# Third cross attention of an eight-part layer chain: stacked bf16 scores of one head against fp32 scores of four heads in two row halves

## Chip, cores and metric

One core of a Trainium2 chip runs the whole program. The metric is the device time of one execution in microseconds; before the change it is 3200.51, the median of three runs.

## The reference

Eight stages follow one another on x (8 batches of 256 tokens, 128 channels): four cross attentions with a context of 512 tokens a batch, each followed by a feed-forward part (a local-attention transformer, two mixtures of experts, a causal transformer with experts). The change is in the third cross attention. It computes, for each batch:

- a router score for each token of the normalised x, and the 64 tokens of 256 with the highest scores, kept in their order of rank;
- queries of these 64 tokens (with rotary factors, divided by the root of 8), keys of the 512 context tokens (with rotary factors) and values, for 16 heads of 8 channels;
- for each head softmax(q k^T) v, scores 64 x 512;
- the result, put back at the places of the chosen tokens (zero elsewhere), times the output weights and the router score, added to x.

All of it is fp32.

## The kernel before

The program is a chain of phases; each is a block in which the five engines run their own instruction streams, ordered by semaphores, and ends in a barrier of all engines (class Phase, L290). Buffers of a stage are held by functions such as hold_wide (L148) and hold_pairs (L211). PSUM has eight banks of 512 fp32 columns a partition.

**Selection** (select_phase, L1989). The router scores are compared all with all. DVE makes the matrix sel, 64 slots a token (L2047), PE turns it (16 transposes, L379), and PE and DVE make the queries of all tokens, times their rotary factors (L2020, L2051). POOL clears the stacks meanwhile, two memsets (L431, L432).

**Attention** (chosen_phase, L2059). Batches run in a loop of the engines, heads in an order written out by hand, with softmax work three heads deep. For each batch three pieces are made on PE in one bank, pG: keys (L2085, DVE multiplies them by rotary factors, L2133), chosen queries (L2089, a matmul with sel, copied at L2136) and values (L2093, copied by ACT at L2115). POOL splits keys and queries into three bf16 parts (L600 to L603), and SP copies the parts with 24 DMAs a batch (L585, L588) so that six products of parts of one head lie beneath one another in one stack of rows. The stacks have two buffers, so SP works a batch ahead; batch 0's are waited for.

For each head then: PE scores it with one bf16 matmul, the stacked queries stationary (L624); DVE takes the maximum of each row (L722); ACT takes the exponential with the row sum (L699); PE turns the 64 x 512 probabilities with four transposes (L659); ACT and DVE copy half each out of PSUM (L709, L764); PE weighs the values, four matmuls with 64 probability columns stationary and 8 value columns moving (L645); DVE multiplies by the inverse of the sum (L752, L759). A head's weighing stands two heads behind its transposes in PE's order. After a batch, one matmul with the turned sel puts the 64 rows back at their places (L2100), and ACT copies them out (L2122). POOL also fetches the weights of the next mixture of experts (L2073).

**Finish** (chosen_finish, L2144): 32 records of projections (L2154) and the addition to x.

Two other stages serve as comparison in what follows. The **fourth cross attention** (wide_cross_phase, L2193) has heads of 64 channels: its scores are fp32 matmuls on 64 rows, the two heads of a pair on the lower and the upper half of the rows (L2224), into different banks; it also transposes fp32 probabilities (L2237) and projects keys (L2258), queries (L2269) and values (L2277) as it goes, and it is written out without loops. The **router** of a mixture of experts (route_phase, L1477) runs matmuls with 128 stationary columns and few moving ones. An fp32 matmul leaves two records, a transpose one.

Of the kernel before, what the change touches and what calls it, by code (L numbers as in the profile page):

```python
# [14 lines left out]
P = 128  # L15
# [24 lines left out]
def pieces(n):  # L40
# [10 lines left out]
            ("l2_ropek", SK), ("slot", L2_CAP), ("earlier", QT * S)],  # L51
# [56 lines left out]
class Memory:  # L108


    def __init__(self, nc, ctx):
# [21 lines left out]
        self.sel = sb("sel", [P, TILES, L2_CAP])  # L133
# [51 lines left out]
    def hold_local(self, nc, ctx, tag):  # L185
# [23 lines left out]
        self.pG = ps("pG", [P, 3, 512])  # L209

# [218 lines left out]
def clear_stacks(pool, m):  # L429

    pool.memset(m.kS, 0.0)  # L431
    pool.memset(m.qS, 0.0)  # L432


def prepare(nc, m, name, clear=False):

    with Phase(nc, name + "_prepare") as ph:
        norm = Normalization(ph)
        turned, copied = ph.sem("turned"), ph.sem("copied")

        if clear:
            @ph.block.gpsimd
            def _(pool):
                clear_stacks(pool, m)
# [24 lines left out]
class Attention:  # L469


    def __init__(self, ph, heads, width_, keys, scale=None, q_rows=P, tiles=QT, mask=None):
        self.H, self.dh, self.NK, self.KC, self.scale = heads, width_, keys, keys // P, scale
        self.rows, self.T, self.mask = q_rows, tiles, mask
        self.paired = width_ == WIDE
        self.one_bank = self.paired and keys == S
        self.queries = self.keys = self.values = None
        self.causal = False
        self.mask_by_batch = False
        self.warm = 0  # L480
        self.mask_ready = ph.sem("mask_ready")
        self.head_ready = ph.sem("head_ready")
        self.scored = ph.sem("scored")
        self.topped = ph.sem("topped")
        self.exped = ph.sem("exped")
        self.turned = ph.sem("turned")
        self.low_copied = ph.sem("low_copied")
        self.high_copied = ph.sem("high_copied")
        self.weighed = ph.sem("weighed")
        self.inverted = ph.sem("inverted")  # L490
        self.normed = ph.sem("normed")

    def count(self, b, n, previous=None):

        if isinstance(n, int) and previous is None:
            n = max(n, 0)
        return b * self.H + (n + 1)  # L500

    def others(self, eng, slot, b):

        with eng.Fori(1, self.H // 4) as r:
            for s in range(4):
                slot(b, 4 * r + s, s, 2 * r + s // 2, None)

    def all_batches(self, eng, slot, ready=None, after=None, end=None):

# [35 lines left out]
def nothing(*args):  # L549
    pass  # L550
# [2456 lines left out]
```

## Time and profile before

| | us |
|---|---|
| median of three runs (3199.01 to 3210.37) | 3200.51 |
| the profiled execution, its own time | 3212.59 |
| its span, first to last instruction | 3210.8 |

| engine | busy us | share of the span |
|---|---|---|
| PE | 2549.1 | 79% |
| PE weight loads | 1591.2 | 50% |
| DVE | 1715.4 | 53% |
| ACT | 1345.3 | 42% |
| POOL | 1010.3 | 31% |

The mean granted clock of PE is 0.867 of 2.4 GHz; it has two levels, 1.0 and 0.5. Shares are means over eight very different stages, so the third cross attention is read by itself: by busy time in its stretch, by groups of lines and in order of time.

### The profile page before, as it was taken

Reading aid. Unit: us, or ns where it says so; the run is one execution under the profiler, and the core shown is the slowest. Engines: PE = TensorE matmul, PEld = TensorE weight load, DVE = VectorE, ACT = ScalarE, POOL = GpSimd, SP = SyncE. Lnnn points to the kernel's source line nnn. Section 1 sums busy time; section 2 is a strip of 40 time slices with the busy share of each in tenths; the row PEclk is TensorE's granted clock in tenths of the full one; section 3 lists DMA queues with packets and bytes.
Section 4 is the critical chain, followed back from the end, with each engine's and each line's share of the span. In section 5 each row is a group of like instructions: output and inputs, shape, how many; then the busy total and the mean of one; then the engine's idle time right before and its main releaser. Section 6 shows DMA issues by size and latency. Waiting matters only on the chain. (4 is left out here: it accounts for less than half of the span.)

```text
span 3210.8 us, 51062 instructions
## 1 busy us (share of the span) xinstructions
PE 2549.1 (79%) x16877; PEld 1591.2 (50%) x16910; DVE 1715.4 (53%) x4147; ACT 1345.3 (42%) x3094; POOL 1010.3 (31%) x970
## 2 busy tenths in 40 slices
PE   2954777577549987996399988978999999469698
PEld 1422554255314434663267765644666666335465
DVE  4767664765447754335454454444554555557333
ACT  1642663266306652221143432225665666314222
POOL 1405760774013310000311100005777677245000
PEclk9986998799759998998675568988999999769899
DMA  5610000000033310000110000001000000033000
GB/s 129 81 10 5 1 1 1 0 1 1 1 87 43 42 13 13 0 0 0 59 30 22 16 18 28 0 0 58 1 1 1 1 1 1 1 41 42 1 0 13
DMA packets 65355, 61.62 MB, mean 19 GB/s; under 512 B 17904, under 2 KB 63472, under 8 KB 64400
## 3 DMA queue, kind: packets, MB, share of 16 engines
q1 hardware_dynamic: 58400, 46.07, 8.7%
q0 software_dynamic: 5040, 12.36, 1.1%
q8 instruction: 107, 1.75, 0.2%
q10 hardware_dynamic: 1728, 0.79, 0.2%
q14 instruction: 80, 0.66, 0.1%
HBM read 24.22 MB, written 1.05 MB: 8 GB/s over the span
## 5 line engine op out<-in xcount | busy, mean ns | idle before, releaser
L2216 POOL TENSOR_SCALAR L3x_prob<-L3x_prob,L3x_inverse 128x512 f32<-128x512 f32 x256 | 396.4, 1567 | 182.9 <-DVE L3x_inverse L2394 182.9
L1431 DVE TENSOR_TENSOR W_probT<-W_prob,W_pS 128x512 f32<-128x512 f32 (+1 forms) x232 | 159.4, 687 | 368.7 <-ACT W_prob L1416 368.7
L1416 ACT ACTIVATE W_prob<-W_pS 128x512 f32<-128x512 f32 (+1 forms) x232 | 138.4, 597 | 456.1 <-PE W_pS L1387 456.1
L1397 PEld LDWEIGHTS W_pT<-fw,W_probT 128*128 128x128 f32 (+1 forms) x1856 | 241.8, 191 | 115.9 <-issue 107.4
L1386 PE MATMUL W_pS<-hT,fw 128*128 (+1 forms) x464 | 241.4, 602 | 26.1 <-DVEq L546 26.1
L1397 PE MATMUL W_pT<-fw,W_probT 128*128 128x128 f32 (+1 forms) x1856 | 246.3, 276 | 6.2 <-DVE W_probT L1431 6.2
L2356 DVE CUSTOM_DVE_ANT_0 L3x_prob<-L3x_pS,L3x_mask_now 128x512 f32<-128x512 f32 x256 | 166.0, 686 | 149.0 <-PE L3x_pS L2224 149.0
L1387 PE MATMUL W_pS<-hT,fw 128*128 (+1 forms) x464 | 239.3, 598 | 0.0
L2301 ACT ACTIVATE L3x_prob<-L3x_prob,L3x_row_top 128x512 f32<-128x512 f32 x256 | 183.0, 716 | 72.3 <-DVE L3x_row_top L2356 72.3
L1221 DVE TENSOR_REDUCE L1x_row_top<-L1x_pS 128x2 f32<-128x1024 f32 x128 | 156.6, 1224 | 73.3 <-PE L1x_pS L1037 72.7
L1166 ACT ACTIVATE L1x_prob_by_key<-L1x_pX 128x512 f32<-128x512 f32 x256 | 148.5, 596 | 100.9 <-PE L1x_pX L1044 99.6
L699 ACT ACTIVATE W_prob<-W_pS,W_top 64x512 f32<-64x512 f32 x128 | 87.3, 682 | 149.9 <-DVE W_top L722 149.9
L2237 PE MATMUL L3x_pT<-const,L3x_prob 128*128 128x128 f32 x1024 | 137.9, 278 | 10.3 <-POOL L3x_prob L2216 10.3
L1387 PEld LDWEIGHTS W_pS<-hT,fw 128*128 128x128 f32 (+1 forms) x464 | 87.4, 188 | 114.9 <-issue 114.9
L645 PEld LDWEIGHTS W_pO<-W_v_narrow,W_probT 128*64 128x64 f32 x1024 | 105.9, 198 | 71.9 <-issue 71.9
L2237 PEld LDWEIGHTS L3x_pT<-const,L3x_prob 128*128 128x128 f32 x1024 | 116.1, 142 | 25.2 <-POOL L3x_prob L2216 13.6
L2224 PE MATMUL L3x_pS<-L3x_kT,L3x_qT 64*128 64x512 f32 x512 | 127.8, 617 | 0.0
L2293 PE MATMUL L3x_pO<-L3x_probT,L3x_v 128*64 128x256 f32 x1024 | 127.0, 391 | 0.7 <-ACT L3x_o_turned L2342 0.7
L1836 ACT ACTIVATE L0f_prob<-L0f_prob,L0f_row_top 128x128 f32<-128x128 f32 (+1 forms) x256 | 106.5, 421 | 50.0 <-DVE L0f_row_top L1890 49.8
L659 PE MATMUL W_pT<-const,W_prob 128*128 128x128 f32 x512 | 125.9, 393 | 1.3 <-ACT W_probT L709 0.5
L645 PE MATMUL W_pO<-W_v_narrow,W_probT 128*64 (+1 forms) x1024 | 117.7, 243 | 11.5 <-ACT W_probT L709 7.8
L431 POOL MEMSET W_kT<- 128x8192 bf16 x1 | 6.9, 6930 | 373.1 <-DVE sel L2047 373.1
(372 smaller groups left out, 5517.8 us busy)
## 6 DMA issues: line engine op xcount, KB each, us to landing
W_kT<-W_qk_part SPq DMA_DIRECT2D x108, 64.0 KB
L0x_key_stack<-xw SPq DMA_DIRECT2D x48, 128.0 KB
L1x_key_stack<-xw SPq DMA_DIRECT2D x96, 64.0 KB
L3f_stacks<-L3f_qk_part SPq DMA_DIRECT2D x96, 64.0 KB
fw<-in_f_L3f SPq DMA_DIRECT2D x1, 4483.5 KB, 14.3
fw<-in_f_L1f POOLq DMA_DIRECT2D x1, 4359.0 KB, 13.5
fw<-in_f_L0f POOLq DMA_DIRECT2D x1, 3890.0 KB, 12.7
fw<-in_f_L2f POOLq DMA_DIRECT2D x1, 3460.0 KB, 11.7
```

The lines of the kernel that those rows point to most:

```text
L645: last = pe.matmul(m.pO[0:rows, s, t, 0:a.dh], m.probT[:, s, c, t * P:t * P + rows], v, start=c == 0, stop=c == a.KC - 1)
L1166: act.activation(m.prob[:, n % 8, 2 * half:2 * half + 2, :], m.pX[:, half, :].rearrange("p (c n) -> p c n", n=S), ACT.Exp).then_inc(a.expe ...
L1221: dve.tensor_reduce(m.top[:, g % 3, at:at + 2], m.pS[:, j % 2, :].rearrange("p (t k) -> p t k", k=SK), AX_X, ALU.max, negate=True).then_in ...
L1386: pe.matmul(prod[0:size, s, :], gate(n % PIECES), moving, start=True, stop=True)
L1387: pe.matmul(prod[0:size, 2 + s, :], up(n % PIECES), moving, start=True, stop=True).then_inc(expanded, 1)
L1397: last = pe.matmul(m.pT[:, e % 2, t * C:(t + 1) * C], hidden[0:size, s, t * P:(t + 1) * P], down(i), start=i == 0 and t == 0, stop=i == PI ...
L1416: act.activation(gated[0:size, s, 0:GROUP], prod[0:size, s, :], func, bias=bias).then_inc(activated, 1)
L1431: ins = dve.tensor_tensor(hidden[0:size, s, 0:GROUP], gated[0:size, s, 0:GROUP], prod[0:size, 2 + s, :], ALU.mult)
L2216: pool.tensor_scalar(prob(u, h, t), prob(u, h, t), m.inverse[:, u % 2, h, t:t + 1], None, ALU.mult).then_inc(a.normed, 1)
L2237: last = pe.transpose(m.pT[:, half, (c * QT + t) * P:(c * QT + t + 1) * P], prob(u, h, t)[:, at:at + P], m.k["ident"])
L2301: act.activation(prob(u, h, t), prob(u, h, t), ACT.Exp, scale=-1.0, bias=m.top[:, u % 2, h, t:t + 1], accum_out=m.total[:, u % 2, h, t:t + ...
L2356: dve.tensor_tensor_reduce(prob(u, h, t), m.pS[:, 2 * t + h, :], m.mask_now[:, b % 2, :], -1.0, 3.0e38, ALU.add, ALU.min, accum_out=m.top[ ...
```

## The change

Stacks, splits and stack DMAs go, and the general Attention and Preparation classes with them. The third cross attention gets an order of its own, written out without loops (class Chosen). The chosen queries of two heads now fill the 128 columns of a stationary block: q_block holds, for each of four blocks, the queries of 64 slots twice, each masked to the 8 rows of its own head (own_head). Keys stay fp32 as they are projected. A unit is two such pairs of heads, one on rows 0 to 63 and one on rows 64 to 127, scored by two fp32 matmuls into two banks; there are four units a batch, 32 in all. Maxima, exponentials, transposes and copies then work on 128 partitions, two heads in each. Weighing has the turned probabilities of a pair stationary (128 columns) and 16 value columns moving; half of each product, one head's rows with the other's columns, is not used. The normalising is done once a batch, into o_pair, whose two halves the matmul with sel (now with each slot twice) adds while it puts rows back.

In slot j PE does, in this order: the scores of unit j; one preparation (keys of a batch in slot 4b-4, queries 4b-3, values 4b-2, the putting back in 4b+7); the transposes of unit j-1; the weighing of unit j-2. ACT copies the first half of the transposes of unit j-2, then takes the exponentials of unit j; DVE copies the second half, then takes the maxima of unit j, and normalises a batch in slot 4b+6. The fetch of the next weights is issued by SP instead of POOL; the phases and the barriers are as many as before.

```diff
-            ("l2_ropek", SK), ("slot", L2_CAP), ("earlier", QT * S)],
+            ("l2_ropek", SK), ("own_head", L2_HEADS // 2), ("slot", 2 * L2_CAP), ("earlier", QT * S)],
...
-        self.sel = sb("sel", [P, TILES, L2_CAP])
+        self.sel = sb("sel", [P, TILES, 2 * L2_CAP])
...
+    def hold_chosen(self, nc, ctx, tag):
+        pairs = L2_HEADS // 2
+        self.kT = sb("kT", [P, 2, SK])
+        self.q_block = sb("q_block", [P, 2, pairs // 2, 2 * L2_CAP])
+        self.v = sb("v", [P, 2, KT, C])
+        self.prob = sb("prob", [P, 2, 2, SK])
+        self.probT = sb("probT", [P, 2, 2, SK])
+        self.top = sb("row_top", [P, 2, 2])
+        self.total = sb("row_total", [P, 2, pairs])
+        self.inverse = sb("inverse", [P, pairs])
+        self.o_pair = sb("o_pair", [P, 2, C])
+        self.pS = ps("pS", [P, 4, SK])
+        self.pT = ps("pT", [P, 2, 512])
+        self.pO = ps("pO", [P, 512])
+        self.pG = ps("pG", [P, 512])
...
-        @ph.block.gpsimd
-        def _(pool):
-            pool.wait_ge(picked, 1)
-            clear_stacks(pool, m)
...
-            turn_pe(pe, m, sel, turned, rows=L2_CAP)
+            for g in range(4):
+                for t in range(4):
+                    last = pe.transpose(m.banks[:, g, t * P:(t + 1) * P], sel[:, 4 * g + t, :], m.k["ident"])
+                last.then_inc(turned, 1)
...
-            dve.tensor_tensor(sel, row(w["slot"], TILES), each(m.own[:, :], L2_CAP), ALU.is_equal).then_inc(picked, 1)
-            turn_out_dve(dve, m, selT, turned, copied, rows=L2_CAP)
...
+class Chosen:
+    UNITS = L2_HEADS // 4
+    def __init__(self, ph):
+        self.count = B * self.UNITS
+        self.slots = range(-self.UNITS, self.count + 4)
...
+    def is_unit(self, u):
+        return 0 <= u < self.count
+    def batch_at(self, slot, first):
+        b, late = divmod(slot - first, self.UNITS)
+        return b if late == 0 and 0 <= b < B else None
 def chosen_phase(nc, m, w, sel, selT, fetch):
+    KEYS, QUERIES, VALUES, NORM, SCATTER = -4, -3, -2, 6, 7
+    dh = C // L2_HEADS
     with Phase(nc, "L2x_attend") as ph:
+        a = Chosen(ph)
+        fetch_sync(ph, fetch)
+        G = m.pG
+        pairs = lambda t: t.rearrange("p (j d) -> p j d", d=2 * dh)
         @ph.block.gpsimd
         def _(pool):
+            pool.memset(m.o_pair[:, :, :], 0.0).then_inc(a.blanked, 1)
         @ph.block.tensor
         def _(pe):
+            free = None
+            for j in a.slots:
+                if a.is_unit(j):
+                    b, i = divmod(j, a.UNITS)
+                    if i == 0:
+                        pe.wait_ge(a.taken_k, b + 1)
+                        pe.wait_ge(a.taken_q, b + 1)
+                    if j >= 2:
+                        pe.wait_ge(a.exped, 2 * (j - 1))
+                    for h in range(2):
+                        rows = slice(h * WIDE, (h + 1) * WIDE)
+                        last = pe.matmul(m.pS[:, 2 * (j % 2) + h, :], m.q_block[rows, b % 2, i, :], m.kT[rows, b % 2, :],
+                                         start=True, stop=True)
+                    last.then_inc(a.scored, 1)
+                b = a.batch_at(j, KEYS)
+                if b is not None:
+                    if free is not None:
+                        pe.wait_ge(*free)
+                    pe.matmul(G[:, :], w["wk"], m.ctxT[:, b * SK:(b + 1) * SK], start=True, stop=True).then_inc(a.made_k, 1)
+                    free = (a.taken_k, b + 1)
+                b = a.batch_at(j, QUERIES)
+                if b is not None:
+                    pe.wait_ge(*free)
                     for t in range(QT):
+                        last = pe.matmul(G[:, 0:L2_CAP], m.h[:, b * QT + t, :], sel[:, b * QT + t, 0:L2_CAP], start=t == 0,
+                                         stop=t == QT - 1)
+                    last.then_inc(a.made_q, 1)
+                    free = (a.taken_q, b + 1)
+                b = a.batch_at(j, VALUES)
+                if b is not None:
+                    pe.wait_ge(*free)
                     for t in range(KT):
+                        at = b * SK + t * P
+                        last = pe.matmul(G[:, t * P:(t + 1) * P], m.ctxT[:, at:at + P], w["wv"], start=True, stop=True)
+                    last.then_inc(a.made_v, 1)
+                    free = (a.taken_v, b + 1)
+                b = a.batch_at(j, SCATTER)
+                if b is not None:
+                    pe.wait_ge(*free)
+                    pe.wait_ge(a.normed, b + 1)
+                    pe.matmul(G[:, 0:S], m.o_pair[:, b % 2, :], selT[:, b * S:(b + 1) * S], start=True,
+                              stop=True).then_inc(a.scattered, 1)
+                    free = (a.placed, b + 1)
+                u = j - 1
+                if a.is_unit(u):
+                    for h in range(2):
+                        pe.wait_ge(a.exped, 2 * u + h + 1)
+                        if u > 0:
+                            pe.wait_ge(a.first_copied if h == 0 else a.second_copied, u)
+                        for c in range(KT):
+                            last = pe.transpose(m.pT[:, h, c * P:(c + 1) * P], m.prob[:, u % 2, h, c * P:(c + 1) * P],
+                                                m.k["ident"])
+                        last.then_inc(a.turned, 1)
+                u = j - 2
+                if a.is_unit(u):
+                    b, i = divmod(u, a.UNITS)
+                    pe.wait_ge(a.taken_v, b + 1)
+                    if i == 0 and b > 0:
+                        pe.wait_ge(a.normed, b)
+                    for h in range(2):
+                        pe.wait_ge(a.first_copied if h == 0 else a.second_copied, u + 1)
+                        at = (i + h * a.UNITS) * 2 * dh
+                        for c in range(KT):
+                            last = pe.matmul(m.pO[:, at:at + 2 * dh], m.probT[:, u % 2, h, c * P:(c + 1) * P],
+                                             m.v[:, b % 2, c, at:at + 2 * dh], start=c == 0, stop=c == KT - 1)
+                    last.then_inc(a.weighed, 1)
         @ph.block.scalar
         def _(act):
+            for j in a.slots:
+                u = j - 2
+                if a.is_unit(u):
+                    act.wait_ge(a.turned, 2 * u + 1)
+                    if u >= 2:
+                        act.wait_ge(a.weighed, u - 1)
+                    act.activation(m.probT[:, u % 2, 0, :], m.pT[:, 0, :], ACT.Copy).then_inc(a.first_copied, 1)
+                if a.is_unit(j):
+                    b, i = divmod(j, a.UNITS)
+                    if j >= 2:
+                        act.wait_ge(a.turned, 2 * (j - 1))
+                    if i == 0 and b >= 2:
+                        act.wait_ge(a.inverted, b - 1)
+                    for h in range(2):
+                        act.wait_ge(a.topped, 2 * j + h + 1)
+                        pair = i + h * a.UNITS
+                        act.activation(m.prob[:, j % 2, h, :], m.pS[:, 2 * (j % 2) + h, :], ACT.Exp,
+                                       bias=m.top[:, j % 2, h:h + 1],
+                                       accum_out=m.total[:, b % 2, pair:pair + 1]).then_inc(a.exped, 1)
+                b = a.batch_at(j, VALUES)
+                if b is not None:
+                    act.wait_ge(a.made_v, b + 1)
+                    if b >= 2:
+                        act.wait_ge(a.weighed, a.UNITS * (b - 1))
+                    act.activation(m.v[:, b % 2, :, :], G[:, :].rearrange("p (t c) -> p t c", c=C),
+                                   ACT.Copy).then_inc(a.taken_v, 1)
+                b = a.batch_at(j, SCATTER)
+                if b is not None:
+                    act.wait_ge(a.scattered, b + 1)
+                    act.activation(wide(m.o)[:, b * S:(b + 1) * S], G[:, 0:S], ACT.Copy).then_inc(a.placed, 1)
         @ph.block.vector
         def _(dve):
+            for j in a.slots:
+                u = j - 2
+                if a.is_unit(u):
+                    dve.wait_ge(a.turned, 2 * u + 2)
+                    if u >= 2:
+                        dve.wait_ge(a.weighed, u - 1)
+                    dve.tensor_copy(m.probT[:, u % 2, 1, :], m.pT[:, 1, :]).then_inc(a.second_copied, 1)
+                if a.is_unit(j):
+                    dve.wait_ge(a.scored, j + 1)
+                    if j >= 2:
+                        dve.wait_ge(a.exped, 2 * (j - 1))
+                    for h in range(2):
+                        dve.tensor_reduce(m.top[:, j % 2, h:h + 1], m.pS[:, 2 * (j % 2) + h, :], AX_X, ALU.max,
+                                          negate=True).then_inc(a.topped, 1)
+                b = a.batch_at(j, KEYS)
+                if b is not None:
+                    dve.wait_ge(a.made_k, b + 1)
+                    if b >= 2:
+                        dve.wait_ge(a.scored, a.UNITS * (b - 1))
+                    dve.tensor_tensor(m.kT[:, b % 2, :], G[:, :], w["l2_ropek"], ALU.mult).then_inc(a.taken_k, 1)
+                b = a.batch_at(j, QUERIES)
+                if b is not None:
+                    dve.wait_ge(a.made_q, b + 1)
+                    if b >= 2:
+                        dve.wait_ge(a.scored, a.UNITS * (b - 1))
+                    heads = 2 * a.UNITS
+                    dve.tensor_tensor(m.q_block[:, b % 2, :, :].rearrange("p i (s q) -> p (i s) q", s=2),
+                                      row(G[:, 0:L2_CAP], heads), each(w["own_head"], L2_CAP),
+                                      ALU.mult).then_inc(a.taken_q, 1)
+                b = a.batch_at(j, NORM)
+                if b is not None:
+                    dve.wait_ge(a.exped, 2 * a.UNITS * (b + 1))
+                    if b > 0:
+                        dve.wait_ge(a.normed, b)
+                    dve.reciprocal(m.inverse[:, :], m.total[:, b % 2, :]).then_inc(a.inverted, 1)
+                    dve.wait_ge(a.inverted, b + 1)
+                    dve.wait_ge(a.weighed, a.UNITS * (b + 1))
+                    if b == 0:
+                        dve.wait_ge(a.blanked, 1)
+                    if b >= 2:
+                        dve.wait_ge(a.scattered, b - 1)
+                    for s in range(2):
+                        rows, part = slice(s * L2_CAP, (s + 1) * L2_CAP), slice(s * dh, (s + 1) * dh)
+                        last = dve.tensor_tensor(pairs(m.o_pair[rows, b % 2, :])[:, :, part],
+                                                 pairs(m.pO[rows, 0:C])[:, :, part], each(m.inverse[rows, :], dh),
+                                                 ALU.mult)
+                    last.then_inc(a.normed, 1)
...
+        sel, selT = m.sel[:, :, :], wide(m.xn)
         with ExitStack() as held:
             m.hold_wide(nc, held, "W2")
             xattn_finish(nc, m, "L1x", w, m.x)
-            rest_of(nc, m, weights_x, weights_f)
+            l1_ffn(nc, m, views(m.fw, FW["L1f"]), weights_x("L2x"))
+            w = views(m.xw, XW["L2x"])
+            prepare(nc, m, "L2x")
+            select_phase(nc, m, w, sel, selT)
+        with ExitStack() as held:
+            m.hold_chosen(nc, held, "L2x")
+            chosen_phase(nc, m, w, sel, selT, weights_f("L2f"))
+        with ExitStack() as held:
+            m.hold_wide(nc, held, "W6")
+            chosen_finish(nc, m, w)
+            l2_ffn(nc, m, views(m.fw, FW["L2f"]), weights_x("L3x"))
...
-    chosen_tables = [tile2((l2_rope(S) / np.sqrt(f(8)))[:, by8]), l2_rope(SK).T[by8], rows(np.arange(L2_CAP)),
+    chosen_tables = [tile2(l2_rope(S) / np.sqrt(f(8))), l2_rope(SK).T, part[:, None] // 8 % 8 == np.arange(8)[None], rows(np.tile(np.arange(L2_CAP), 2)),
...
```

## Rows read from the trace of the kernel before

**Rows 1.** The page, its first line.

```profile
span 3210.8 us, 51062 instructions
```

**Rows 2.** Windows: stretch, us; busy us of PE, PEld, DVE, ACT, POOL; PEclk; DMA.

```profile
1590.55:1911.80 321.25, 304.88 (x1760) 227.57 (x1792) 159.93 (x528) 138.34 (x400) 45.07 (x46) 0.60 0.10 22
...
1700.00:1860.00 160.00, 155.01 (x800) 116.63 (x814) 73.18 (x237) 64.71 (x181) 22.98 (x24) 0.50 0.10 22
...
2196.00:2760.00 564.00, 544.78 (x3487) 345.03 (x3488) 292.00 (x822) 353.96 (x816) 397.68 (x262) 0.99 0.00 1
...
1597.00:1614.00 17.00, 15.88 (x149) 11.91 (x151) 12.57 (x45) 10.64 (x34) 3.73 (x5) 1.00 0.19 45
...
1211.40:1215.10 3.70, 3.66 (x16) 3.27 (x16) 1.71 (x5) 3.14 (x8) 0.00 (x0) 0.50 0.00 0
...
1215.30:1218.50 3.20, 1.72 (x16) 1.75 (x16) 0.54 (x1) 1.28 (x1) 0.00 (x0) 1.00 0.02 5
```

**Rows 3.** Timeline of PE, one head of the third cross attention: start, us.

```profile
1710.27 0.63 PE L624 MATMUL W_pS<-W_kT,W_v 128*128 x1
1710.84 1.02 PE L645 MATMUL W_pO<-W_v_narrow,W_probT 128*64 x8
1711.79 1.12 PE L659 MATMUL W_pT<-const,W_prob 128*128 128x128 f32 x4
1712.70 0.63 PE L624 MATMUL W_pS<-W_kT,W_v 128*128 x1
```

**Rows 4.** Timeline, the selection's end and the attention's start.

```profile
1551.90 6.93 POOL L432 MEMSET W_v<- 128x8192 bf16 x1
...
1555.04 2.29 DVE L2051 TENSOR_TENSOR h<-W_pS,xw 128x2048 f32<-128x2048 f32 x1 [5.67 <-PE W_pS L2020]
...
1563.08 2.05 PE L2085 MATMUL W_pG<-ctxT,xw 128*128 128x512 f32 x2 [8.08 <-POOL W_prob L2075]
...
1565.91 1.11 PE L2089 MATMUL W_pG<-sel,W_x_now 128*128 128x64 f32 x4 [0.78 <-DVE W_qT L2133]
...
1567.34 2.08 PE L2093 MATMUL W_pG<-xw,W_ctx_now 128*128 128x128 f32 x8 [0.32 <-DVE W_qT L2136]
```

**Rows 5.** Timeline of PE, the fourth cross attention.

```profile
2401.92 1.12 PE L2258 MATMUL L3x_pG<-ctxT,xw 128*128 128x512 f32 x2
2402.97 1.99 PE L2224 MATMUL L3x_pS<-L3x_kT,L3x_qT 64*128 64x512 f32 x8
2404.89 0.70 PE L2269 MATMUL L3x_pG<-hT,xw 128*128 128x256 f32 x2
2405.43 1.04 PE L2237 MATMUL L3x_pT<-const,L3x_prob 128*128 128x128 f32 x8
2406.30 1.06 PE L2277 MATMUL L3x_pG<-xw,ctxT 128*128 128x128 f32 x8
```

**Rows 6.** Timeline of PE, the router before the first mixture of experts, two stretches.

```profile
1216.78 1.59 PE L1477 MATMUL W_pG<-fw,hT 128*128 128x7 f32 x13 [1.66 <-PEq L310]
...
1219.17 2.92 PE L1477 MATMUL W_pG<-fw,hT 128*128 128x7 f32 x13
```

**Rows 7.** Groups by line, 1590.55 to 1911.80: busy us, mean ns, idle before.

```profile
L722 DVE TENSOR_REDUCE W_top<-W_pS 64x1 f32<-64x512 f32 x128 | 87.1, 681 | 50.9 <-DMA key_mask<-mask_part 25.5 <-PE W_pS L624 22.8 <-issue 2.3
```

**Rows 8.** Timeline of ACT and DVE, the fourth cross attention's start.

```profile
2189.26 0.72 ACT L2301 ACTIVATE L3x_prob<-L3x_prob,L3x_row_top 128x512 f32<-128x512 f32 x1 [0.40 <-DVE L3x_row_top L2356]
...
2189.99 0.70 ACT L2301 ACTIVATE L3x_prob<-L3x_prob,L3x_row_top 128x512 f32<-128x512 f32 x1
...
2197.64 0.69 DVE L2363 COPY L3x_probT<-L3x_pT 128x512 f32<-128x512 f32 x1 [1.06 <-PE L3x_pT L2237]
```

**Rows 9.** Timeline, the attention's last copy and the finish.

```profile
1911.42 0.38 ACT L2122 ACTIVATE o<-W_pS 128x256 f32<-128x256 f32 x1 [3.60 <-PE W_pS L2100]
...
1912.66 6.51 PE L2154 MATMUL W_pS<-xw,o 128*128 128x128 f32 x32 [1.28 <-PEq L310]
```

**Rows 10.** DMA issues: KB each, us to landing.

```profile
fw<-in_f_L2f POOLq DMA_DIRECT2D x1, 3460.0 KB, 11.7
```

More of the change, by code:

```diff
@@ L426, in _, with prepare @@
         sp.wait_ge(fetched, 16)
[L429 to L435, printed above, removed]
+def prepare(nc, m, name):
     with Phase(nc, name + "_prepare") as ph:
@@ L466, in _ @@
                 last.then_inc(turned, 1)
[L469 to L508, printed above, removed]
-        def batch(b, previous):
-            if ready is not None:
-                ready(b)
-            for i in range(self.H if self.H == 8 else 4):
-                slot(b, i, i % 4, i // 2, previous)
-                if after is not None:
-                    after(b, i, previous)
-            if self.H > 8:
-                self.others(eng, slot, b)
-        batch(0, None)
-        with eng.Fori(0, B - 1) as b:
-            batch(b + 1, b)
-        for i in range(self.H, self.H + 3):
-            slot(B - 1, i, i % 4, i // 2, None)
-        if end is not None:
-            end()
-    def has(self, i, back, previous):
-        return not isinstance(i, int) or (i - back < self.H and (i >= back or previous is not None))
-    def head(self, b, i, back, previous):
-        return (previous, i - back + self.H) if isinstance(i, int) and i < back else (b, i - back)
 def opened(eng, *sems, by=1):
@@ L546, in opened @@
         eng.sem_inc(s, by)
-def nothing(*args):
-    pass
-def queries_slot(pool, m, a, before=nothing, more=nothing):
-    nq = a.T * a.rows
-    def slot(b, i, place, j, previous):
-        if place % 2 == 0 and a.has(i, 0, previous):
-            before(b, j)
-            pool.wait_ge(a.scored, a.count(b, i - 2, previous))
-            pool.tensor_tensor(m.q_head[:, place:place + 2, 0:nq], a.queries(b, j).broadcast_to([P, 2, nq]),
-                               each(a.scale[:, 0:2], nq), ALU.mult).then_inc(a.head_ready, 2)
-            more(b, place, j)
-    return slot
@@ L2868, in build, with l1_ffn @@
         store_phase(nc, m, out)
[L2871 to L2872 removed]
+def l1_ffn(nc, m, w, fetch):
     prepare(nc, m, "L1f")
@@ L2888, in rest_of @@
     moe_phase(nc, m, "L2f", m.x, [laid_side_by_side(w, L2F_HID)(e) for e in range(1 + L2F_EXPERTS)],
-              [n for _, n in pieces(L2F_HID)], ACT.Silu, [None, *range(L2F_EXPERTS)],
-              fetch=weights_x("L3x"))
+              [n for _, n in pieces(L2F_HID)], ACT.Silu, [None, *range(L2F_EXPERTS)], fetch=fetch)
 def kernel(**inputs):
```

315 lines of the change are left out of this document (18 added, 297 removed).

## The prediction

> **What bounds it now.** I read the page first: the span of the profiled execution is 3210.8 us [rows 1] against its own time of 3212.59, and the row of clock tenths dips to 5 and 6 where the third cross attention runs. Then busy time by stretch. The eight batches, from the first score at 1590.55 to the last copy's end at 1911.80, take 321.25 us, in which PE is busy 304.9 us, DVE 159.9 and ACT 138.3 [rows 2]. So PE bounds it, but not at full speed: from 1700 to 1860 PE is busy 155 of 160 us at a granted clock of 0.50 (1.2 GHz), while the fourth cross attention (2196 to 2760) holds 0.99 (2.4 GHz) with PE equally full [rows 2]. Last the timeline of one head: score at 1710.27, eight weighing records (1.02 us), four transposes (1.12), next score at 1712.70, so 2.43 us a head [rows 3]; at that pace 128 heads would take 311 us. Only early on, 1597 to 1614, was the full clock granted [rows 2].
>
> Ahead of that lie 31.7 us more, since the selection ends at 1558.83 [rows 4]: the stage is 352.97 us in all. The keys of batch 0 start at 1563.08 and the values end near 1569.4 [rows 4]; the 21 us up to 1590.55 go into splitting in three bf16 parts on POOL and 24 stack DMAs on SP, one behind the other.
>
> **What goes.** The splits and copies on POOL, 216 stack DMAs on SP, and their wait ahead of batch 0. The two clearing memsets in the selection end at 1558.83; the DVE multiply beside them ends at 1557.33 [rows 4]. The compare that makes the selection matrix writes 2048 columns a partition instead of 1024; a 2048-column DVE pass takes 2.29 us [rows 4], so half of it is new, 1.1 on DVE's path. The selection then ends at 1558.4, a gain of 0.4 us; without the memset as cover the 1.1 is a plain cost. The turning of the selection keeps its 16 transposes.
>
> **One unit (two pairs, four heads), on PE, at the full clock.** There are 32.
> - Scores: two fp32 matmuls, two records each, 512 columns, on 64 rows each. The fourth attention does this: eight records from 2402.97 to the next line at 2404.89, 1.92 us [rows 5]. Each key projection of two records of the same width takes 1.05 there, so eight in a row would be some 3.4; the two halves do run at once. Four records: two steps of 0.43 plus 0.21 for entering and leaving, 1.07.
> - Transposes: eight, 0.87 (2405.43 to 2406.30) [rows 5].
> - Weighing: eight matmuls with 128 probability columns stationary and 16 value columns moving, 16 records. Nearest row: the router, 13 records of 7 columns in 1.59 us, a last one of 0.25 off, 0.111 each; in its slow stretch 13 in 2.92, 0.213 each [rows 6]. 16 make 1.78.
> - Two changes of group at about 0.1 (scatter-sized matmul: 0.54 start to start for 0.43 of columns [rows 5]): 0.2.
>
> Sum 3.92; 32 units 125.4 us. **Four preparations a batch** on PE: keys 1.05, queries four records 0.54, values eight 0.96 (0.87 and a change), scatter 0.54 [rows 5]: 3.1, eight batches 24.8.
>
> DVE and ACT beside it, per unit: two maxima of 0.68 [rows 7], one copy of 0.69, two exponentials at 0.73 start to start, one copy of at most 0.69 [rows 8], and about 0.5 for a batch's share: under 2.7 each against PE's 4.7. The reads are of 128 partitions where the old rows have 64; that the fourth attention's 128x512 exponential takes 0.72 [rows 8] says that this costs nothing.
>
> **Waits that it adds.** The transposes of unit j-1 stand behind unit j's scores and wait for exponentials and copies: 0.1 + 0.69 + 0.1 + 1.5 + 0.6 (values copy, one unit in four) + 0.69 + 0.1 = 3.8 us after the scores of j-1 end. In that time PE has a preparation, transposes and weighing of earlier units and the next scores, 4.7 to 5.5: hidden. Not hidden: the first weighing of a batch waits until the batch before is normalised, since pO is single. The normalising (a reciprocal and two multiplies of 64 columns, each under the 0.38 of a 256-column copy [rows 9]; I take 0.8 with handovers) runs behind two maxima: 0.1 + 1.36 + 0.8 + 0.1 = 2.4 us after the scores, when PE has values and transposes for 1.8. Behind this wait on PE stand the next scores. 0.6 each, seven times: 4.2, between 0 and 8.
>
> **Ends.** Start-up, by the gap ahead of the finish (1911.80 to 1912.66 [rows 9]): 0.9. Batch 0 at the half clock: keys 2.05, DVE 0.69, queries 1.11, DVE 0.69, values 2.08 [rows 4, 8], with handovers 6.8; 2.55 of it is in the preparations already, so 4.25. About 7 us after that at half clock cost 3.5; the old stage lost the full clock that it had at 1597 to 1614 [rows 2], so some dips here too, as much again: 7 in all (0 to 25). After the last weighing: normalising 1.0, copy of 0.38 [rows 9], waits of the last two units 1.0: 2.4. POOL's one memset (256 columns) is over long before the first normalising. The weight fetch leaves POOL's queue for SP's; it lands in 11.7 us [rows 10] inside a stage of 169, and nothing on SP stands behind it. This attention's weights grow from 1984 to 2056 columns a partition; they are fetched during the mixture of experts ahead, from 1231.6 on, some 270 us before they are needed.
>
> Stage: 0.9 + 4.25 + 7 + 125.4 + 24.8 + 4.2 + 2.4 = 169.0 us, against 352.97, and 0.4 from the selection: 184.4. The finish (6.51 us of projections, mostly slow [rows 9]) may run with the full clock left over: 0 to 1.7, I take 1. **Gain 185 us.** Off 3212.6 this is 3027.6; that execution is 12 above the median of the three runs, 3200.51, so 3015 for the median.
>
> **Rivals.**
> - *The clock stays at half.* The old stage is proof that a full PE can be held at 0.50 [rows 2], and the new one has weighing with few columns too (the router fell from 0.111 to 0.213 a record while it ran without a pause [rows 6]). Then scores 1.92, transposes 1.74, weighing 3.41, changes 0.2: 7.27, 32 times 232.6; preparations 45 less batch 0's 4.4, start 0.9 + 6.8, tail 3.5: 284.4, a gain of 69, so 3132. Against it: the fourth attention, of the same parts but for the weighing, holds 0.99 [rows 2], and in the new order PE waits for less, while the old stage, once it had the full clock, waited for each head's exponential (PE busy 15.9 of 17 us even so). What do transposes do to the clock? PE did nothing but 16 of them from 1211.4 to 1215.1 at 0.50, and the next stretch was granted 1.00 [rows 2]. The Trainium skill, "TensorE: Matmul & The Clock Gate", Part 4 (PE-mode transpose), says that the full clock does not engage for transposes, which don't count as activity in the same way; by that rule the transposes, a fifth of a unit, would pull towards this rival and its 3132. The trace does not agree with it. Chance of this rival: 11%.
> - *The two score matmuls run one after the other*, so that the change doesn't do what it says: 0.86 a unit, +27, 3042. The fourth attention's row [rows 5] has the same two halves and banks: 5%.
> - *The chain over DVE and ACT binds*: 3.8 us plus handovers that I price too low; once it passes 5, a unit follows it. One us a unit is +32, 3047. 6%.
> - *No overlap.* If one wait ties a unit to the one before, everything runs in turn, PE idles half the time and the clock falls: scores 1.92, maxima 0.9, exponentials 1.6, transposes 1.84, copy 0.79, weighing 3.41, preparations 1.4: 11.9 us, 32 times 380, with ends 386: 32 slower, 3233. It decides from 10.9 us a unit. Against it: each wait names a unit one or two back, and every buffer between engines is double but pO, pT and pG. 3%.
>
> **Numbers.** The forecast has 75%, the rivals 11, 5, 6 and 3. The predicted time is the forecast's, 3015. Lower end: no changes of group (6.4), no waits for the normalising (4.2), full clock after batch 0's preparation (7), no tail (2.4): 2995. Upper end: serial scores or the chain, 3047, or dips of 25 us, with a few us of unpriced waits: 3055. This leaves out the half clock, the slow side and some tails of the forecast. Half a per cent (16 us) is about what a measurement of this kernel can tell from no change: all cases but the last are faster by more, 97%; of the last I give 2 to slower, 1 to same.
>
> **What would show it.** Right: the stage near 169 us with a granted clock above 0.9; scores of a unit in four overlapping records; weighing 16 records in about 1.8 us; PE busy over 90%, DVE and ACT near half; SP with no stack DMAs. Wrong: 0.50 in the middle of the stage (half clock); four score records at 0.43 steps one by one (serial); PE idle ahead of the transposes with ACT's or DVE's copy as releaser (chain); first scores waiting for the exponentials (no overlap).

## The result, and the profile after

The changed kernel takes 3026.64 us, the median of four runs (3025.31 to 3031.72); the ratio to the kernel before is 0.9459, with a 95% interval of 0.9418 to 0.9500. The forecast was 3015 in a range of 2995 to 3055. The profiled execution took 3025.31 us, 187.3 less than the profiled one of before; from the sum, 185 had been expected. A fourth run of the kernel before, taken with these, was 3241.60 us, and over all thirteen on record it took 3191.99 to 3243.78: a single execution of it says less than one of the changed kernel.

The page's row of clock tenths before, then the first line and that row after. The third cross attention is in the 20th to 24th digit before (6, 7, 5, 5, 6) and in the 21st to 23rd after (7, 9, 8).

```profile
PEclk9986998799759998998675568988999999769899
```

```profile
span 3023.5 us, 46226 instructions
...
PEclk7986898789976999899879889979999999589899
```

Busy time by stretch (columns as in [rows 2]): the preparation of batch 0, a stretch out of the middle, the end, and the whole attention.

```profile
1561.46:1568.20 6.74, 5.14 (x14) 3.21 (x14) 1.38 (x2) 0.00 (x0) 0.31 (x1) 0.50 0.88 333
...
1586.00:1605.00 19.00, 18.92 (x138) 14.94 (x137) 9.90 (x18) 8.94 (x23) 0.00 (x0) 1.00 0.00 1
...
1700.00:1723.69 23.69, 21.42 (x98) 18.32 (x96) 5.95 (x13) 5.13 (x13) 0.00 (x0) 0.58 0.00 1
1561.46:1723.69 162.23, 157.90 (x1024) 122.12 (x1024) 76.88 (x136) 69.64 (x177) 0.31 (x1) 0.91 0.06 23
```

PE is busy 18.92 of 19 us at 1.00 (2.4 GHz), where [rows 2] had 0.50 for the same engine, just as full. DVE and ACT are half busy. From 1700 on the clock averages 0.58.

The timeline of PE over one batch. It answers to [rows 3] (one head, 2.43 us) and [rows 5].

```profile
1600.72 1.13 PE L1734 MATMUL L2x_pS<-L2x_kT,L2x_q_block 64*128 64x512 f32 x4
1601.78 1.13 PE L1741 MATMUL L2x_pG<-ctxT,xw 128*128 128x512 f32 x2
1602.74 1.04 PE L1773 MATMUL L2x_pT<-const,L2x_prob 128*128 128x128 f32 x8
1603.62 1.86 PE L1786 MATMUL L2x_pO<-L2x_v,L2x_probT 128*128 128x16 f32 x16
1605.40 1.13 PE L1734 MATMUL L2x_pS<-L2x_kT,L2x_q_block 64*128 64x512 f32 x4
1606.46 0.66 PE L1747 MATMUL L2x_pG<-sel,h 128*128 128x64 f32 x4
1606.96 1.05 PE L1773 MATMUL L2x_pT<-const,L2x_prob 128*128 128x128 f32 x8
...
1610.69 1.16 PE L1756 MATMUL L2x_pG<-xw,ctxT 128*128 128x128 f32 x8
1611.68 1.04 PE L1773 MATMUL L2x_pT<-const,L2x_prob 128*128 128x128 f32 x8
1612.79 1.93 PE L1786 MATMUL L2x_pO<-L2x_v,L2x_probT 128*128 128x16 f32 x16
...
1615.71 0.70 PE L1763 MATMUL L2x_pG<-xn,L2x_o_pair 128*128 128x256 f32 x2
1616.25 1.04 PE L1773 MATMUL L2x_pT<-const,L2x_prob 128*128 128x128 f32 x8
...
1618.91 1.13 PE L1734 MATMUL L2x_pS<-L2x_kT,L2x_q_block 64*128 64x512 f32 x4
```

From start to next start: scores 1.06, transposes 0.88, weighing 1.78, and between them the four preparations with 0.96, 0.50, 0.99 and 0.54. A batch is 18.19 us. The wait for the normalising stands at 1612.56: the transposes begin at 1611.68 and take 0.88, the weighing begins at 1612.79, 0.23 late. DVE's normalising multiplies end at 1612.70.

The timeline at the end of the selection, the start and the end of the attention.

```profile
1558.45 2.29 DVE L1674 TENSOR_TENSOR h<-W_pS,xw 128x2048 f32<-128x2048 f32 x1 [3.93 <-PE W_pS L1643]
...
1568.23 2.08 PE L1734 MATMUL L2x_pS<-L2x_kT,L2x_q_block 64*128 64x512 f32 x4
...
1700.27 1.09 PE L1773 MATMUL L2x_pT<-const,L2x_prob 128*128 128x128 f32 x8
1702.51 2.35 PE L1786 MATMUL L2x_pO<-L2x_v,L2x_probT 128*128 128x16 f32 x16 [1.14 <-issue]
1704.79 2.08 PE L1734 MATMUL L2x_pS<-L2x_kT,L2x_q_block 64*128 64x512 f32 x4
...
1723.30 0.39 ACT L1821 ACTIVATE o<-L2x_pG 128x256 f32<-128x256 f32 x1 [8.78 <-PE L2x_pG L1763]
...
1724.51 5.35 PE L1884 MATMUL W_pS<-xw,o 128*128 128x128 f32 x32 [1.25 <-PEq L333]
```

The selection ends at 1560.74 and the last copy at 1723.69: the stage is 162.95 us, against 352.97 before. In the last batch no preparation stands ahead of the first weighing, and PE idles 1.14 us there. The trace puts this down to "issue"; the normalising multiplies on DVE run from 1701.95 to 1702.41, and the weighing starts 0.1 behind them, so it is the wait for the normalising. In the middle of that weighing the clock falls: the scores at 1704.79 take 2.08 us instead of 1.13. The finish takes 5.35 us, against 6.51 [rows 9].

Two small things beside it. The selection ended 1.9 us later than before although it began 4.1 later, so it took 2.2 us less. And the norms, transposes and router behind the finish gave 2.5 us back; PE was busy 10.64 us there at a clock of 0.55, against 9.02 at 0.64.

### The profile page after: what moved, and what is told of

It is laid out like the page before. It is cut to its first block and busy times, and to the rows that moved or that the text cites. A ratio compares the mean times of both kernels' runs of the same rounds, so it can differ in the third digit from the quotient of the medians.

```text
span 3023.5 us, 46226 instructions
## 1 busy us (share of the span) xinstructions
PE 2394.9 (79%) x16127; PEld 1479.8 (49%) x16128; DVE 1631.5 (54%) x3753; ACT 1275.0 (42%) x2869; POOL 941.1 (31%) x913
## 5 line engine op out<-in xcount | busy, mean ns | idle before, releaser
L2093 DVE COPY L3x_probT<-L3x_pT 128x512 f32<-128x512 f32 x128 | 88.5, 692 | 39.2 <-PE L3x_pT L1967 39.0
L2446 ACT ACTIVATE L3f_prob_by_key<-L3f_pX 128x512 f32<-128x512 f32 x96 | 53.9, 595 | 117.8 <-PE L3f_pX L2320 115.1
L671 PE MATMUL L1x_pS<-L1x_key_stack,L1x_query_stack 51*128 51x512 bf16 x256 | 99.0, 415 | 0.0
## 6 DMA issues: line engine op xcount, KB each, us to landing
fw<-in_f_L2f SPq DMA_DIRECT2D x1, 3460.0 KB, 10.8
```

## The experiments

"Stage" is always the stretch from the end of the selection to the end of the attention's last copy, in the profiled execution. e1 to e7 and e9 are one execution each, on several chips; what lies outside the stage took 2857.9 to 2868.7 us in the traces of all eleven kernels, so the stages are compared and not the whole times.

| kernel | stage, us | time of the profiled execution, us |
|---|---|---|
| before | 352.97 | 3212.59 |
| changed | 162.95 | 3025.31 |
| e1, before with four matmuls a head | 277.73 | 3141.18 |
| e2, scores on one half of the rows | 269.14 | 3134.66 |
| e3, last batch apart | 154.40 | 3018.45 |
| e4, no lag | 335.31 | 3196.76 |
| e5, wait filled with a key projection | 156.91 | 3015.32 |
| e6, wait filled with transposes | 156.92 | 3014.82 |
| e7, scores on all rows | 175.10 | 3042.97 |
| e8, last batch apart, banks for batch 0 | 152.18 | 3010.68 |
| e9, half of the selection turned | 162.94 | 3031.65 |

### Is it the clock, or the number of instructions?

e1, the old kernel with work added that nothing uses:

```diff
         a = Attention(ph, L2_HEADS, C // L2_HEADS, SK, q_rows=L2_CAP, tiles=1)
+        a.warm = 4
```

> The kernel before, with four matmuls of 128 bf16 columns added behind each head of the third cross attention (their result is not used). Theory: most of the gain of the change is the clock. A head took 1.42 us at the full clock (1596.98 to 1603.33 and on) and 2.43 at half; the four add 0.31 us at the full clock, as the 512-column bf16 score does. If they keep the clock up, the attention takes 31.7 + 128 x 1.75 = 256 us instead of 353, and the whole about 3105. Rival: the old order cannot hold the full clock, whatever is added, and the gain came from the fewer and wider instructions: granted clock near 0.5 to 0.6, a head 2.8 to 2.9 us, the attention about 400 us, the whole about 3250.

Busy time by stretch in e1, then the timeline of PE over one head:

```profile
1635.49:1840.29 204.80, 195.90 (x1966) 157.59 (x1993) 137.89 (x453) 110.05 (x343) 35.14 (x37) 1.00 0.13 30
```

```profile
1700.37 0.38 PE L624 MATMUL W_pS<-W_kT,W_v 128*128 x1
...
1701.74 0.39 PE L675 MATMUL W_pS<-onesb 128*128 128x128 bf16 x4
1701.96 0.38 PE L624 MATMUL W_pS<-W_kT,W_v 128*128 x1
```

More work made the old stage 75 us shorter: the clock stayed at 1.00 from 1635 on, and a head took 1.59 us with the four matmuls (0.22 of it). The 256 us that I had expected left out the preparations of the batches, about 3 us each, their waits, and a stretch from 1625 to 1636 that ran at 0.53. So the rival falls: with this work added the old order holds the full clock. Without the four matmuls' 128 x 0.22 = 28 us the old order at the full clock would be near 250 us, an estimate. Of the 190 us that the stage lost, some 103 are by this estimate the clock, 24 the shorter start (31.7 to 7.5 us), and about 63 the fewer and wider instructions; no run checks this split.

### Do the two halves work at once?

e2 puts both score matmuls on the first 64 rows, e7 on all 128:

```diff
-                        rows = slice(h * WIDE, (h + 1) * WIDE)
+                        rows = slice(0, WIDE)       # e2
+                        rows = slice(0, P)          # e7
```

> The changed kernel, but both score matmuls of a unit read the 64 rows of the first half, so the second pair's scores are those of the first pair (the second pair of every unit is left out). Theory: the two halves of the rows work at once, and on the same half they cannot: scores 1.06 to 1.92 us a unit, 32 x 0.86 = 27.5 us more in the stage, which goes from 163 to about 190, clock still near 1.00. Rival: the four records are bound by something both have in common (the moving columns, the banks they write), so nothing changes: stage 163, within 2 us.

The timeline of PE in e2, then busy time by stretch:

```profile
1757.59 1.98 PE L1734 MATMUL L2x_pS<-L2x_kT,L2x_q_block 64*128 64x512 f32 x4
1759.50 0.70 PE L1763 MATMUL L2x_pG<-xn,L2x_o_pair 128*128 128x256 f32 x2
```

```profile
1568.40:1721.00 152.60, 152.60 (x572) 106.23 (x572) 45.60 (x78) 42.36 (x104) 0.00 (x0) 0.62 0.02 8
1721.00:1755.00 34.00, 34.00 (x105) 23.33 (x104) 9.07 (x16) 7.46 (x20) 0.00 (x0) 0.50 0.00 0
1755.15:1775.60 20.45, 20.45 (x122) 14.75 (x121) 8.03 (x13) 7.09 (x19) 0.00 (x0) 1.00 0.00 0
```

The scores do take 1.91 us at the full clock, 0.85 more, as the theory had it, so the two halves do work at once. But the stage grew by 106 us, not by 27.5: PE is busy without a pause, and yet the granted clock is 0.62, then 0.50, and 1.00 for the 20 us in which the score row stands. e7 was made to part the direct cost from the clock.

> The changed kernel, with both score matmuls of a unit on all 128 rows, one behind the other (each then adds the scores of both pairs, so the scores are not the reference's). With both on one half of 64 rows the stage grew by 106 us where 27.5 had been expected, and the clock went up and down. Theory: the direct cost is the 27.5 us, and the rest came with the clock, which falls when half of the rows lie still; on all rows the scores take as long, but the clock holds: stage about 190, granted clock near 1.00. Rival: two score matmuls in a row delay the maxima, and the waits that follow let the clock fall; then the stage is about 269 again. A third: the records take longer on all rows; the score row shows it.

Busy time by stretch in e7, then the timeline of PE:

```profile
1574.80:1735.20 160.40, 157.35 (x997) 121.52 (x995) 74.87 (x132) 67.28 (x174) 0.00 (x0) 1.00 0.00 1
```

```profile
1604.19 1.96 PE L1734 MATMUL L2x_pS<-L2x_kT,L2x_q_block 128*128 128x512 f32 x4
1605.99 0.60 PE L1763 MATMUL L2x_pG<-xn,L2x_o_pair 128*128 128x256 f32 x2
1606.42 1.04 PE L1773 MATMUL L2x_pT<-const,L2x_prob 128*128 128x128 f32 x8
1607.30 1.86 PE L1786 MATMUL L2x_pO<-L2x_v,L2x_probT 128*128 128x16 f32 x16
1609.00 1.96 PE L1734 MATMUL L2x_pS<-L2x_kT,L2x_q_block 128*128 128x512 f32 x4
```

On all rows the clock holds 1.00, so the theory stands, on one execution of each: what e2 lost beyond the direct cost, some 79 us, went with the clock. On all rows the direct cost is smaller than 27.5, though. The stage is 175.1; set beside e5 and e6 (further down), whose clock held about as long, that is 18.2 more. The scores take 1.80 to the next start against 1.06, but the weighing ahead of them only 1.70 against 1.78, and the scatter behind them 0.43 against 0.54: 0.55 a unit, 17.6 in 32. So what stands ahead of and behind 64-row scores takes about 0.1 us more each, and beside scores on all rows it does not. The Trainium skill, "TensorEngine Tiling (Array Packing)", Key Properties, says that a change of the tiling mode drains TensorE; the 0.1 us on each side of the 64-row scores agrees with it.

### Does the order hide the chain over DVE and ACT?

```diff
-                u = j - 1
+                u = j
                 if a.is_unit(u):          # PE, transposes
```

> The changed kernel, with the transposes of a unit directly behind its own scores on PE instead of one unit later. Theory: the order written out hides the chain over DVE and ACT. Without the lag PE waits in each unit for two maxima, two exponentials and a copy, about 0.1 + 0.68 + 0.1 + 1.5 + 0.6 = 3.0 us, less what a preparation covers (0.75 a unit): 2.2 us or more. At the full clock that is 32 x 2.2 = 70 us more (stage about 235); with so much idle the clock falls too, and a unit takes 7.3 + 2.2 at half, preparations 5.6 a batch: about 350 us. I expect the second. Rival: the lag is worth little, since PE has other work in its queue: stage under 185.

Busy time by stretch in e4, then the timeline of PE:

```profile
1581.40:1893.10 311.70, 259.22 (x968) 196.89 (x966) 68.42 (x124) 61.94 (x160) 0.00 (x0) 0.50 0.00 1
```

```profile
1709.45 2.08 PE L1734 MATMUL L2x_pS<-L2x_kT,L2x_q_block 64*128 64x512 f32 x4
...
1714.72 1.94 PE L1773 MATMUL L2x_pT<-const,L2x_prob 128*128 128x128 f32 x8 [2.04 <-ACT L2x_probT L1798]
...
1719.82 2.08 PE L1734 MATMUL L2x_pS<-L2x_kT,L2x_q_block 64*128 64x512 f32 x4
```

PE waits 2.04 us for ACT's copy in this unit, which takes 10.37 us at half clock; 311.7 us of the stage run at 0.50. The stage is 335.31 us, near the 350 expected. One step of lag is worth 172 us here: 52 us are PE's idle time, the rest is the clock. So the rivals "chain" and "no overlap" were real dangers, and what kept them away was the lag.

### What is left: the end and the start

e3 takes the wait of the last batch away, e5 and e6 leave it and fill it:

```diff
-                    if i == 0 and b > 0:
+                    if i == 0 and 0 < b < B - 1:
                         pe.wait_ge(a.normed, b)
+                    if i == 0 and b == B - 1:
+                        pe.wait_ge(*free)
...
-                            last = pe.matmul(m.pO[:, at:at + 2 * dh], m.probT[:, u % 2, h, c * P:(c + 1) * P],
+                            last = pe.matmul(out(b)[:, at:at + 2 * dh], m.probT[:, u % 2, h, c * P:(c + 1) * P],
```

(out(b) is G for the last batch and pO for the others; the last two scatters go into pO's bank instead of G), and in e5

```diff
+                    if i == 0 and b == B - 1:
+                        pe.wait_ge(*free)
+                        pe.matmul(G[:, :], w["wk"], m.ctxT[:, 0:SK], start=True, stop=True)
                     if i == 0 and b > 0:
                         pe.wait_ge(a.normed, b)
```

(in e6 eight transposes of ctxT into G stand in place of this matmul).

> The changed kernel, with the last batch's weighing in the bank of the preparations, which is free by then, so that its first weighing does not wait for the normalising of the batch before (PE idle 1.14 us ahead of it, and the clock fell to 0.50 at 1703.85, inside the gap's stretch). Theory: that gap let the clock fall. Without it the clock holds until the last scores are done, some 5 us later or more, so the stage is 1.1 us (the gap) plus 3 to 8 us shorter: 154 to 159. Rival: the clock falls because the last units have no preparations beside them; then it falls at the same place, and the stage is 1 us shorter only: 162.

> The changed kernel, with one more key projection (512 columns, 0.96 us, its result not used) on PE ahead of the last batch's first weighing, in the 1.14 us in which PE waits for the normalising. Theory: the clock fell because PE sat idle there; filled, it holds as it did with the last batch apart: the fall comes some 7 us later, and the stage is near 155 us, although nothing is waited for less. Rival: only the shorter way helps (no wait, PE's queue further ahead); with the filler the clock falls at the same place and the stage stays at 163.

> As the filled wait, but with eight transposes of constant data (0.87 us) instead of the key projection. By the traces so far (16 transposes alone ahead of a granted clock of 1.00 in the kernel before) transposes are work like other work to the clock: the same 155 us as with the key projection, within 1 us. Rival, after the rule of the Trainium skill (TensorE: Matmul & The Clock Gate, Part 4), by which transposes do not count as activity in the same way: the clock falls as in the changed kernel, stage 163.

The timeline of PE in e3, then in e5, in e6, and at the same place in e7:

```profile
1706.29 1.13 PE L1736 MATMUL L2x_pS<-L2x_kT,L2x_q_block 64*128 64x512 f32 x4
...
1711.51 4.43 PE L1790 MATMUL L2x_pG<-L2x_v,L2x_probT 128*128 128x16 f32 x32
```

```profile
1701.50 1.02 PE L1782 MATMUL L2x_pG<-ctxT,xw 128*128 128x512 f32 x2
1702.76 1.96 PE L1789 MATMUL L2x_pO<-L2x_v,L2x_probT 128*128 128x16 f32 x16 [0.23 <-DVE L2x_o_pair L1871]
1704.64 1.13 PE L1734 MATMUL L2x_pS<-L2x_kT,L2x_q_block 64*128 64x512 f32 x4
```

```profile
1700.83 1.04 PE L1783 MATMUL L2x_pG<-const,ctxT 128*128 128x128 f32 x8
...
1703.97 1.13 PE L1734 MATMUL L2x_pS<-L2x_kT,L2x_q_block 64*128 64x512 f32 x4
```

```profile
1722.55 1.04 PE L1773 MATMUL L2x_pT<-const,L2x_prob 128*128 128x128 f32 x8
1724.87 1.93 PE L1786 MATMUL L2x_pO<-L2x_v,L2x_probT 128*128 128x16 f32 x16 [1.28 <-issue]
```

In e3, e5 and e6 the last scores take 1.13 us, at the full clock; it falls only in the last 32 weighing records. e5 waits as long as the changed kernel does, and is 6.0 us shorter: in this order the clock goes with the idle PE, and with the gap filled the thin units of the last batch do not lose it. e6 gives the same to 0.01 us. By the rule of the Trainium skill, "TensorE: Matmul & The Clock Gate", Part 4 (PE-mode transpose), that the expectation tells, e6 should have lost the clock; these runs do not agree with it.

But the gap alone is not enough. In e7 PE idles 1.28 us at the same place with no filler, and the granted clock stays 1.00 until 1735.2, 10 us behind it, where the changed kernel's fell 1.3 us behind it; what differs there is the scores, on all rows and 1.80 us a unit instead of 1.06. How much work around a gap keeps the clock was not measured.

e8 adds to e3 that the preparations of batch 0 go to three score banks:

```diff
+        into = lambda b, n: G if b else m.pS[:, n, :]
...
-                    pe.wait_ge(*free)
+                    if b:
+                        pe.wait_ge(*free)
...
-                    pe.matmul(G[:, :], w["wk"],
+                    pe.matmul(into(b, 0)[:, :], w["wk"],
```

(queries and values in the same way, and their readers).

> The kernel with the last batch apart, and the preparations of batch 0 into three of the score banks, which are empty then, so that queries and values do not wait for the copies of keys and queries (0.78 us each). Theory: the first scores come 1.5 us sooner, and the stage is 154.4 - 1.5 = 153 us, the whole about 3016 to 3018. Rival: the sooner start shifts the moment at which the clock rises (it rose 2.5 us after the first scores began) and the 1.5 us are lost or doubled: stage 151 to 155.

The timeline of PE in e8:

```profile
1560.62 2.05 PE L1744 MATMUL L2x_pS<-ctxT,xw 128*128 128x512 f32 x2 [3.08 <-PEq L333]
...
1565.15 1.74 PE L1737 MATMUL L2x_pS<-L2x_kT,L2x_q_block 64*128 64x512 f32 x4
```

The first scores stand 4.53 us behind the first record, against 6.74 in the changed kernel: 2.2 us sooner, where the two waits had promised 1.5, and the clock rose before these scores were done. The stage is 152.18, 2.2 shorter than e3, within the rival's span and not on the theory's number, and the median of four runs 3014.34 us (3010.68 to 3015.59), all below the lowest of the changed kernel's four (3025.31). The two were not run side by side, so no interval stands for this pair; the stages differ by 10.8 us, the medians by 12.3. The ratio to the kernel before is 0.9378 (0.9294 to 0.9462).

### Why is the selection 2.2 us shorter?

1.5 us were the memset, less 1.06 for the longer comparison. The other 1.7 came from the query projections behind the turned selection: 32 records in 3.84 us instead of 5.57. e9 turns 64 slots as before:

```diff
-                    last = pe.transpose(m.banks[:, g, t * P:(t + 1) * P], sel[:, 4 * g + t, :], m.k["ident"])
+                    last = pe.transpose(m.banks[0:L2_CAP, g, t * P:(t + 1) * P], sel[:, 4 * g + t, 0:L2_CAP], m.k["ident"])
```

> The changed kernel, with the selection turned for the first 64 slots only, as before the change (the second 64 rows of the turned selection are left out, so the second pair's results go nowhere useful). From the start of the selection's comparison to the start of the multiply that rotates the queries the kernel before took 11.29 us (11.37 in the run with added matmuls); the eight runs with 128 slots took 10.65 to 10.68, although the comparison is 1.06 us longer, since the 32 query projections behind the transposes took 3.84 us instead of 5.57. Theory: 16 transposes of 128 columns bring the full clock forward, 16 of 64 columns do not; with 64 the projections take 5.5 us again and the stretch 12.3 us. Rival: it is the place of the stretch in time, or the longer comparison ahead of it, that sets the clock, and the stretch stays at 10.7 us.

The timeline of PE in e9:

```profile
1552.37 3.62 PE L1638 MATMUL W_pS<-const,sel 128*64 128x128 f32 x16 [32.00 <-DVE sel L1670]
...
1556.77 3.84 PE L1643 MATMUL W_pS<-xw,hT 128*128 128x128 f32 x32 [0.78 <-DVE xn L415]
```

My theory falls: with 64 columns the projections still take 3.84 us. The longer comparison shifts the stretch in time, and that may be what the clock answered to; this was not tried further and stays open. The stage, 162.94 us, repeats the changed kernel's to 0.01, the fall of the clock at its end included.

## Why the prediction was right, and where its terms were off

- **What bounds it, and that the clock would come up**: right. The rival of half clock had 11%; the stretch from 1570.7 to 1703.9 runs at 1.00. e1 shows that the old stage was held back by its clock, as the reading of [rows 2] had it. One part of that reading was wrong: the full clock was not granted only from 1597 to 1614. It came back, for 14 us at 0.99 in the row below and near 1635 and 1880 too; a mean of 0.60 over 321 us could not come from 17 us at 1.00.

```profile
1662.00:1676.00 14.00, 12.88 (x116) 10.17 (x118) 9.28 (x32) 8.01 (x24) 5.75 (x6) 0.99 0.10 23
```

- **The unit**, 3.92 us: measured 3.73. Scores (1.07, measured 1.06), transposes (0.87, 0.88) and weighing (1.78, 1.78) came out by their rows; the router's 0.111 a record [rows 6] was the right neighbour. The two changes of group (0.2) were counted twice: e7 shows that only the 64-row groups cost a change, and the 1.07 and the neighbours' own rows already held that. This is the term that was mis-sized, by 6.1 us over 32 units.
- **Preparations**, 3.1 a batch: measured 2.99, 0.9 us less over eight batches.
- **Start**, 7.7 us from the selection to the first scores: 7.49; half of the 0.2 less is counted with the preparations.
- **Chain over DVE and ACT** hidden: right, PE is busy 157.9 of 162.2 us; e4 shows that without the lag it would not be.
- **Waits for the normalising**, seven times 0.6: measured 0.23 six times and 1.14 once, 2.5 instead of 4.2. The step took every batch to have values and transposes beside it; the last one has no values.
- **Half clock**, 7 us in two parts of 3.5: the first was about 1.3 (first scores 2.01 us to the next start instead of 1.06, the keys behind them 1.28 instead of 0.96). The second was about 9: so much less would the records from 1702.51 on take at the durations that they have in the middle of the attention. It came at the end, not in the middle, and that it hangs on the wait there (e5) was not seen. 3.4 too little. One of the two parts was drawn from the reading of 1597 to 1614, which was wrong.
- **Selection and finish**: 0.4 and 1 us expected, 2.2 and 1.2 measured, with 2.5 given back behind the finish.
- **The rivals**: scores one behind the other were priced at 0.86 a unit and 3042. e2 measures 0.85 a unit, but 3134.66, for the clock, which that rival had left out. That e7, one behind the other on all rows, took 3042.97 is luck: its stage is only 18.2 us longer than e5's, and the rest of its execution 9.5. No overlap was to take 11.9 us a unit and 3233; e4 has 10.37 and 3196.76.
- **The stage** was to be 169.0 and is 162.95. The terms differ by -6.1 (units), -0.9 (preparations), -0.1 (start), -1.7 (waits), +3.4 (clock) and -0.1 (tail): -5.5 of -6.05. The clock term stood against the others and hid over a third of their error.
- **From the profile to the median**: the execution before lay 12 us above its median, and I took the 12 off again. The changed kernel's profiled execution lies 1.3 below its median. So 3027.6 for an execution was near (3025.31), and 3015 for the median was 12 too low. That step failed: single executions of the old kernel spread over 52 us (3191.99 to 3243.78), those of the changed one over 6, and an offset of one execution of the first says nothing of the second. Only one trace of the old kernel is kept, so where its 12 us lay stays open. The 185 us of gain against 187.3 are in part luck too: the stage lost 6 us more than the sum had, the selection 1.8 more, but it began 4.1 later and 2.5 came back behind the finish.

## What to carry to other kernels

Read the granted clock beside the busy share: a full engine at 0.50 may gain more from work that keeps it dense than from having less of it, and an edit that gives half of the array nothing to do can cost several times its direct price (e2: 106 us, of which some 27 were direct). Where an order is written out, look at the first and the last round, in which the filler of the middle is missing; a wait of 1.1 us there took six more with it. Put work into such a gap; here a key projection and eight transposes whose results nothing uses did equally well.

## What was not expected of the hardware

- PE busy without a pause for 152.6 us, its score matmuls on one half of the rows only, was granted 0.62, and 0.50 for 34 us after that (e2); with the same four records on all rows it was 1.00 (e7), and so it was with both halves at once.
- An idle stretch of 1.14 us between transposes and few-column weighing was followed by a fall from 1.00 to 0.50 that lasted to the attention's end, 20 us; with eight transposes in the gap it held 7 us longer (e6). Behind an idle stretch of 1.28 us at the same place, with the scores on all rows, it stayed at 1.00 for 10 us more (e7).
- Added matmuls, whose result nothing uses, took 75 us off the old stage (e1).
